# Low passes one group later, sums by an accumulating DMA, wider splits, nine fp32 tiles instead of eleven, a ring of eight

**Trace summary.** One profiled execution on the slowest core, in us unless ns is written; L12 is line 12 of the kernel. 1 busy time (PEld: TensorE's weight loads), 2 busy tenths in 40 slices (PEclk: granted clock), 3 DMA queues, 4 the chain that ended last, 5 costly groups with the idle time before them and its releaser, 6 DMA issues. The chain is left out here.

```text
span 560.3 us, 7782 instructions
## 1 busy us (share of the span) xinstructions
PE 554.9 (99%) x2013; PEld 377.5 (67%) x2013; DVE 534.8 (95%) x484; ACT 388.4 (69%) x517; POOL 514.9 (92%) x336
## 2 busy tenths in 40 slices
PE   8999999999999999999999999999999999999997
PEld 3455677777776777777767767676676766767664
DVE  4689999999999999999999999999999999999985
ACT  2355786967769686786967769586786957768552
POOL 2287999999999999999999999999999999999995
PEclk9999999999999999999999999999999999999999
DMA  8996992936739184581927639194582927530001
GB/s 315 425 412 239 425 418 78 369 120 254 271 102 369 53 340 184 191 333 59 366 99 275 249 122 361 47 354 163 212 312 75 368 82 287 220 134 17 2 1 37
DMA packets 21103, 122.41 MB, mean 218 GB/s; under 512 B 2400, under 2 KB 3552, under 8 KB 8928
## 3 DMA queue, kind: packets, MB, share of 16 engines
q1 hardware_dynamic: 21088, 122.24, 57.1%
HBM read 121.70 MB, written 0.52 MB: 218 GB/s over the span
## 5 line engine op out<-in xcount | busy, mean ns | idle before, releaser
L593 POOL TENSOR_TENSOR zl<-z,zh 128x512 fp32r<-128x512 f32 (+1 forms) x273 | 461.5, 1735 | 16.8 <-ACT zh L472 16.6
L384 DVE TENSOR_TENSOR z<-xb,h_in 128x1024 f32<-128x1024 f32 x259 | 304.8, 1214 | 9.2 <-ACT h_in L530 4.1
L472 ACT ACTIVATE zh<-z 128x512 fp32r<-128x512 f32 (+1 forms) x273 | 214.6, 796 | 105.1 <-DVE z L384 93.4
L696 PE MATMUL acc<-zl,wh 128*128 128x512 f32 x531 | 247.1, 521 | 0.1
L696 PE MATMUL acc<-zh,wh 128*128 128x512 f32 x546 | 212.9, 394 | 0.0
L696 PE MATMUL acc<-zh,wl 128*128 128x512 f32 x500 | 196.7, 393 | 0.0
L696 PE MATMUL acc<-z,wn 128*128 128x512 f32 x334 | 170.3, 591 | 0.0
L696 PEld LDWEIGHTS acc<-zh,wh 128*128 128x128 f32 x546 | 102.8, 188 | 57.6 <-issue 31.7
L696 PEld LDWEIGHTS acc<-zl,wh 128*128 128x128 f32 x531 | 99.3, 188 | 56.5 <-issue 33.4
L472 ACT ACTIVATE zh<-zv 128x1024 fp32r<-128x1024 f32 (+1 forms) x91 | 87.2, 958 | 38.8 <-DVE zv L384 37.7
L696 PEld LDWEIGHTS acc<-zh,wl 128*128 128x128 f32 x500 | 93.7, 187 | 22.7 <-issue 0.5
(11 more groups left out here) (36 smaller groups left out, 85.9 us busy)
## 6 DMA issues: line engine op xcount, KB each, us to landing
xb<-in_x_rows SPq DMA_DIRECT2D x80, 1024.0 KB, 5.0
xr<-in_xr_rows SPq DMA_DIRECT2D x15, 1024.0 KB, 5.3
xr<-in_xr_rows SPq DMA_DIRECT2D x16, 768.0 KB, 4.5
x<-in_x_rows SPq DMA_DIRECT2D x16, 256.0 KB, 3.5
xb<-in_w SPq DMA_DIRECT2D x2, 768.0 KB, 12.4
xr<-in_xr_rows SPq DMA_DIRECT2D x2, 512.0 KB, 5.2
xb<-in_w SPq DMA_DIRECT2D x2, 512.0 KB, 10.3
xb<-in_w0a SPq DMA_DIRECT2D x1, 448.0 KB, 5.0
```

Source lines behind the costliest of these rows:

```text
L384: dve.tensor_tensor(to, xs[0:rw, t0:t0 + n, :], h[layer][0:rw, :].unsqueeze(1).to_broadcast([rw, n, B]), ALU.mult).then_inc(z_made, 1)
L472: act.activation(zh[0:rw, zh_at(i, s):zh_at(i, s) + k, :], src, ACT.Copy).then_inc(zh_ready, 1)
L593: pool.tensor_tensor(zl[0:rw, slot, 0:p, :], z[0:rw, slot, 0:p, :], hi.bitcast(F32), ALU.subtract).then_inc(pool_split, 1)
L696: mm = pe.matmul(into[:], w, zz, start=first and m == 0, stop=last and m == len(parts) - 1)
```

**Starting point.**

- median of three runs: 561.9 us
- profiled execution: 562.05 us
- its span: 560.3 us
- granted TensorE clock, mean: 0.999
- TensorE busy (PE): 554.9 us, 99%
- VectorE busy (DVE): 534.8 us, 95%
- GpSimd busy (POOL): 514.9 us, 92%
- ScalarE busy (ACT): 388.4 us, 69%
- DMA: 122.41 MB, mean 218 GB/s

**Computes.**

```python
def _cin(x, Ws, bs):
    F0 = x.shape[1]
    h = x
    outs = []
    n = len(Ws)
    for i, (W, b) in enumerate(zip(Ws, bs)):
        L = W.shape[-1]
        Fk = h.shape[1]
        Wr = W.reshape(F0, Fk, L)
        z = jnp.einsum('bfd,bgd->bfgd', x, h)
        cur = jax.nn.relu(jnp.einsum('bfgd,fgl->bld', z, Wr) + b[None, :, None])
        if i != n - 1:
            h = cur[:, :L // 2]
            direct = cur[:, L // 2:]
        else:
            direct = cur
        outs.append(direct)
    return jnp.concatenate(outs, axis=1).sum(-1)
```

**Change tried.** Five things change together:

- On TensorE, the zl passes of a group are issued after the zh and native passes of the next group of the same layer; the last group of a stage issues its own at once. Native tiles now come after the zh passes of their group.
- The two adds of GpSimd per iteration become one DMA that GpSimd issues and that adds `direct` to `sums` in memory (each now one tile of two rows of 512).
- GpSimd splits four pairs of neighbouring groups with one instruction each (2 + 1 tiles), VectorE forms four pairs of groups with one instruction each.
- Groups 3 and 7 of layer 2 are wholly split, so 9 tiles of an iteration instead of 11 stay native.
- The ring of products has 8 groups instead of 12; zh has two places for each of its 8 groups instead of alternately two and one.

```diff
-RING = 12
+RING = 8
...
-       2: [PP, PN, VV, PN, PP, PN, VV, PN, PN, PS]}
+       2: [PP, PN, VV, PP, PP, PN, VV, PP, PN, PS]}
...
+SUM_LATE = STEP[1, 7]
+LAYER_ENDS = (A_LAST, B_LAST, C_LAST)
+TOGETHER = (1, 5, 18, 21)
+SPLIT_TOGETHER = (6, 8, 12, 18)
...
-    return slot // 2 * 3 + slot % 2 * 2
+    return GROUP * slot
...
-        zh = sb("zh", [P, HIGHS // 2 * 3, B], F32R)
+        zh = sb("zh", [P, HIGHS * GROUP, B], F32R)
...
+        direct = sb("direct", [P, 2, B], F32)
+        sums = sb("sums", [P, 2, B], F32)
+        direct01, direct2, sum01, sum2 = direct[:, 0, :], direct[:, 1, :], sums[:, 0, :], sums[:, 1, :]
...
-            def make(i, s, par):
...
-                over = groups_over(i, s)
+                over = groups_over(i, s + many - 1)
+                if many > 1:
+                    assert slot + many <= RING and n == GROUP == tiles_of(layer, g + 1) and STEPS[s + 1] == (layer, g + 1, off)
+                    assert mix(i, s)[0] == mix(i, s + 1)[0] == 0
+                    n = many * GROUP
...
-                    to = z[0:rw, slot, 0:n, :]
+                    to = z_rows[0:rw, GROUP * slot:GROUP * slot + n, :]
...
-                                  ALU.mult).then_inc(z_made, 1)
+                                  ALU.mult).then_inc(z_made, many)
...
-                    make(i, s, par)
+                    both = not (isinstance(i, int) and (i < 1 or i == D - 1))
+                    if both and s in TOGETHER:
+                        make(i, s, par, 2)
+                    elif not (both and s - 1 in TOGETHER):
+                        make(i, s, par)
...
-                if layer == 1:
-                    act.wait_ge(added01, i + 1)
+                if layer == 1 and not (isinstance(i, int) and i < 1):
+                    act.wait_ge(summed, 16 * i)
...
-                if p == 0:
+                slot, many = slot_of(i, s), 1
+                if p == 0 or s in SPLIT_TOGETHER:
                     return
+                if s - 1 in SPLIT_TOGETHER:
+                    assert mix(i, s - 1) == PP and slot > 0
+                    p, slot, many = p + GROUP, slot - 1, 2
                 pool.wait_ge(zh_ready, rounded_over(i, s))
-                hi = zh[0:rw, zh_at(i, s):zh_at(i, s) + p, :]
-                pool.tensor_tensor(zl[0:rw, slot, 0:p, :], z[0:rw, slot, 0:p, :], hi.bitcast(F32),
-                                   ALU.subtract).then_inc(pool_split, 1)
...
-                pool.wait_ge(acc_read[2], i)
-                pool.wait_ge(added2, i)
-                pool.tensor_tensor(sum2[:], sum2[:], direct2[:], ALU.add).then_inc(added2, 1)
-
-            def add_first(i):
-
-                pool.wait_ge(acc_read[1], i + 1)
-                pool.wait_ge(acc_read[0], i + 2)
-                pool.wait_ge(added01, i + 1)
-                pool.tensor_tensor(sum01[:], sum01[:], direct01[:], ALU.add).then_inc(added01, 1)
+                at = zh_at(i, s - many + 1)
+                pool.tensor_tensor(zl_rows[:, GROUP * slot:GROUP * slot + p, :], z_rows[:, GROUP * slot:GROUP * slot + p, :],
+                                   zh[:, at:at + p, :].bitcast(F32), ALU.subtract).then_inc(pool_split, many)
...
+                    due = s == (SUM_LATE if number and i == 1 else 1) and not (number and i < 1)
+                    if due:
+                        pool.wait_ge(acc_read[0], i + 1)
+                        pool.wait_ge(acc_read[1], i)
+                        if number and i == 1:
+                            pool.wait_ge(added01, 1)
+                            pool.wait_ge(added2, 1)
+                        else:
+                            pool.wait_ge(acc_read[2], i - 1)
+                            pool.wait_ge(summed, 16 * (i - 1))
                     split_products(i, s)
-                    if s == 1 and not (number and i < 1):
-                        add_first(i - 1)
-                    if s == B_LAST + LAG[2] + 1 and not (number and (i < 1 or i == D - 1)):
-                        add_last(i)
+                    if due:
+                        pool.dma_start(sums[:], direct[:], accum_op=ALU.add).then_inc(summed, 16)
 
...
+                if split and s != C_LAST:
+                    pe.wait_ge(zh_ready, rounded_over(i, s))
+                    for k in range(split):
+                        t = GROUP * g + k
+                        at, hi = SPLIT[layer, t], zh[:, zh_at(i, s) + k, :]
+                        pe.matmul(into[:], wh[:, at, :], hi, start=first and k == 0, stop=False)
+                        if not (layer and t == HALF):
+                            pe.matmul(into[:], wl[:, at, :], hi, start=False, stop=False)
+                if split == 0:
+                    pe.wait_ge(z_made, groups_over(i, s))
+                for k in range(split, n):
                     t = GROUP * g + k
                     if from_stage(i, s):
                         d = Q if (layer, t) == (0, 6) else H if layer and t == HALF else P
...
+                        d, w = P, wn[:, NATIVE[layer, t], :]
+                    mm = pe.matmul(into[:], w, z[0:d, slot, k, :], start=first and k == 0, stop=last and split == 0 and k == n - 1)
+                if split == 0:
+                    mm.then_inc(group_used, 1)
+
+            def lows(i, s):
+                layer, g, _ = STEPS[s]
+                v, p, _ = mix(i, s)
+                if v:
+                    pe.wait_ge(vect_split, vect_over(i, s))
+                elif p:
+                    pe.wait_ge(pool_split, pool_over(i, s))
+                else:
+                    return
+                for k in range(v + p):
+                    lo = zh[:, zh_at(i, s) + k, :] if s == C_LAST else zl[:, slot_of(i, s), k, :]
+                    mm = pe.matmul(bank(i, s)[:], wh[:, SPLIT[layer, GROUP * g + k], :], lo,
+                                   start=False, stop=s in LAYER_ENDS and k == v + p - 1)
...
+                waiting = None
                 for s in steps_of(i):
-                    group(i, s)
+                    heads(i, s)
+                    if waiting is not None:
+                        lows(i, waiting)
+                    waiting = s
+                    if s in LAYER_ENDS or s == STEP[2, ORDER[TAIL - 1]]:
+                        lows(i, s)
+                        waiting = None
+                assert waiting is None
```

More of the change, by code:

```diff
@@ L63 @@
 STEADY = 1
-HIGH, WHOLE, LOW = range(3)
+SUM_LATE = STEP[1, 7]
+LAYER_ENDS = (A_LAST, B_LAST, C_LAST)
+TOGETHER = (1, 5, 18, 21)
+SPLIT_TOGETHER = (6, 8, 12, 18)
 assert len(STEPS) % RING == 0 == len(STEPS) % HIGHS
@@ L128 @@
         assert _v + _p + _n == tiles_of(_layer, _t // GROUP)
-        assert _v + _p <= 2 - STEP[_layer, _t // GROUP] % 2
         _to = SPLIT if _t % GROUP < _v + _p else NATIVE
@@ L229, in cin_kernel @@
         zv = pb("zv", [P, 2, B])
+        z_rows = z[:].rearrange("p s k b -> p (s k) b")
+        zl_rows = zl[:].rearrange("p s k b -> p (s k) b")
         stage = xb[1][:].rearrange("p t (a l) -> p (t a) l", l=L)
@@ L247, in cin_kernel @@
         acc_read = {n: sem(f"acc{n}_read") for n in (0, 1, 2)}
-        added01, added2 = sem("added01"), sem("added2")
+        added01, added2, summed = sem("added01"), sem("added2"), sem("summed")
         blank_ready, cleared, less_ready = sem("blank_ready"), sem("cleared"), sem("less_ready")
@@ L354, in _, with make @@
         def _(dve):
-            def make(i, s, par):
+            def make(i, s, par, many=1):
                 layer, g, off = STEPS[s]
@@ L364, in make @@
                 elif layer == 0:
-                    dve.wait_ge(xr_in[g // XLOAD], 16 * (i + 2))
+                    for q in range(g // XLOAD, (g + many - 1) // XLOAD + 1):
+                        dve.wait_ge(xr_in[q], 16 * (i + 2))
                     if g == 0:
@@ L370, in make @@
                     nth = (i + off) // 2 if isinstance(i, int) else (i + off - (par + off) % 2) // 2
-                    dve.wait_ge(x_in[(par + off) % 2][g // XLOAD], 16 * (nth + 1))
+                    for q in range(g // XLOAD, (g + many - 1) // XLOAD + 1):
+                        dve.wait_ge(x_in[(par + off) % 2][q], 16 * (nth + 1))
                     if g == 0:
@@ L411, in iteration @@
                     split(i, s)
-            dve.memset(sum01[:], 0.0).then_inc(cleared, 1)
-            dve.memset(sum2[:], 0.0).then_inc(cleared, 1)
+            dve.memset(sums[:], 0.0).then_inc(cleared, 1)
             folded, first = stage_at(0, 0), STEP[0, 0]
@@ L433, in _ @@
             dve.wait_ge(group_used, groups_over(D - 1, A_LAST))
-            dve.wait_ge(added01, D)
+            dve.wait_ge(summed, 16 * (D - 1))
             dve.scalar_tensor_tensor(sum01[H:L, :], acc[1][H:L, :], less[H:L, 1:2], sum01[H:L, :],
@@ L437, in _ @@
             dve.wait_ge(group_used, groups_over(D - 1, B_LAST))
-            dve.wait_ge(added2, D - 1)
             dve.scalar_tensor_tensor(sum2[:], acc[2][:], less[:, 2:3], sum2[:], ALU.max, ALU.add).then_inc(added2, 1)
```

(55 more changed lines are left out.)

**Predicted.** TensorE was taken to bound the period of 33.48 us; 0.36 us saved per period gives 33.12, some 31 tiles make 5.6 us over the run. Most of it was expected to arrive: 557.3 us, range 554.5 to 565.0.

**Outcome.** The edit cost 1.3% of the run time.

The kernel after takes 569.38 us (median of four runs, 568.88 to 569.53) against 561.6 us before (four runs, 560.82 to 562.2): a ratio of 1.0134, 95% interval 1.0121 to 1.0146. It is slower by 7.8 us; the forecast was 557.3 us.

The account below looks back on a forecast made before the run.

Parts of the forecast that it names:

- TensorE bounds the steady state: Steady period: TensorE busy for all 33.48 us; splitting two third-layer fp32 tiles saves 0.36 us per period, giving 33.12.
- GpSimd at 31.9 us plus the DMA's issue: GpSimd per period: 31.9 us plus one unpriced DMA issue; up to 1.2 us free, over 1.5 us lengthens the period.
- VectorE just under 33.1 us: VectorE per period: four joined products save about 0.07 us each, keeping it just under 33.1 us.
- The step that failed: VectorE's joined products save 0.07 us each; its smaller lead from the ring of eight and later slots may cost some gain, unsized.
- slack at the ends of layers: Waits that gather at the ends of layers get slack from the cost of ring and later low passes; no size given.
- The strongest way to the other side: DMA issue holds GpSimd about 2 us, period near 33.95, time near 569 us; slower by over 0.3% had chance 0.19.

**Why the prediction was wrong.**

The main cause of the slower time is one joined product. VectorE forms groups 3 and 4 of layer 2 (steps 21 and 22) in one instruction of 2.29 us, which in the ring of eight also waits 0.32 us for a slot. Made with two instructions, everything else as changed, the kernel took 562.54 us instead of 569.38: 6.8 of the 7.8 us between the change and the kernel before (561.6). Both products come at its end, ScalarE rounds the first of them 1.2 us later, does its relus and the rounding of the second behind that, and GpSimd's last split of the iteration starts 1.0 us later. TensorE waits for that split, and its passes behind it come 0.58 and 0.36 us late in turn; the period was 33.70 us with the joined product and 33.18 without it.

Point by point:

- The forecast said that TensorE bounds the steady state and would save 0.36 us per period by splitting two of eleven fp32 products. Right, nearly in size: with the joined product taken apart the mean period was 33.18 us against 33.51 before (0.33), and with eleven fp32 products again TensorE's own period went from 33.17 to 33.49 (0.32).
- It put GpSimd at 31.9 us plus the DMA's issue, with 1.2 us to spare for it. Right: 32.89 us busy, of which the issue is 0.87.
- It put VectorE just under 33.1 us, with 0.07 us saved for each joined product. Right within 0.1 us: 33.14 us busy in the kernel after, 33.08 in 33.18 with the pair apart, and 0.06 us for each joined product.
- The step that failed: it took the joined products as a saving of 0.07 us each and let the ring of eight and the later zl passes "cost some of the gain", without a number, with slack at the ends of layers against it. By the run with the pair apart that term was 0.52 us per period (33.70 less 33.18), more than the whole gain of 0.36. A sum of busy times does not hold it. The rows to look at were ScalarE's: in that order the relus that open the next layer stand behind the rounding of the joined product.
- Of that term, with a ring of twelve and the product still joined, 0.32 of the 0.52 us came back (period 33.38 us), the size of the slot wait; the other 0.20 stayed. That run makes room by letting remainders of the weights of layer 2 share places, so layer 2 is computed with wrong remainders. Without the joined product nothing of the term is left, even with the ring of eight. That the later zl passes make the slot late is read from the trace and was not run.
- It had no term for the start. The first adding DMA is issued at 60.3 us among loads that fill the DMA engines, and lands after 10.7 us instead of 4.5; ScalarE's relu waits 4.1 us for it, and iteration 1 ends 3.8 us later relative to its begin. The waits and the landing in the kernel after:

```profile
ACT h_in L493 <- DMA sums<-direct: 4.1, 1, 4.1
```

```profile
DMA to landing us min/median/max: 4.5/4.5/10.7
```

Issued six steps earlier it left VectorE waiting 2.4 us for a load instead, and the time fell by only 1.0 us, hardly beyond the spread of those runs (with the pair apart by 1.6, and the wait was 2.5). With GpSimd adding that first sum itself, and the pair apart, it fell by 1.9 us to 560.64. The rest went into TensorE's wait for splits behind the add.
- It had no term for the end. In the last 34 us GpSimd splits ten times without a gap and TensorE waits for it, so the two fp32 products that are now split gain nothing there. Of the 1.5 us lost at the end, the pair apart gave back 1.3 (52.8 to 51.6 us from the last relu of layer 2), and going back to eleven fp32 products only another 0.2.

```profile
533.29 28.03 POOL L607 TENSOR_TENSOR zl<-z,zh 128x1536 fp32r<-128x1536 f32 x10 [1.05 <-ACT zh L483]
```

- The strongest way to the other side was named at 569 us, and 569.4 us came, but not by it: it had the DMA's issue hold GpSimd for 2 us, and the issue took 0.87. The agreement of the numbers is chance.

With the pair apart, the best two forms of the first sum give 560.6 and 560.9 us, 0.2% under the kernel before and not to be told apart. The remaining 3.3 us to the forecast lie mostly at the start and the end. With the add on GpSimd, ScalarE's fifth copy of `x3` (there is one in each period) still stands 1.7 us later than before, the eleven periods behind it gain 3.4 us, and the stretch from the last copy to the end takes 0.6 us longer, where the forecast counted TensorE's saving and GpSimd sets the pace. What the later zl passes, the joined splits and the other three joined products do by themselves was not run.

**What to carry to other kernels.**

Where three engines are full to within 2%, a longer instruction is not only a saving of its fixed cost: its first half comes out as late as its second, and everything in order behind it on the next engine moves with it. Before joining two instructions, find the engine that reads the first half and what stands behind that read; join where it only feeds work, not where a relu or another opener of the next stage queues behind it. And a DMA that a later instruction must wait for is priced at the busiest moment at which it is issued, not at its median.

**What the runs showed of the hardware.**

The adding DMA of 128 rows of 4 KB (two rows of 512 fp32) holds GpSimd for 0.87 us (median of 15). The start of the next split stands 0.61 us after its own, and the splits behind it are recorded 0.2 to 0.3 us longer until GpSimd next idles, without the distance of their starts growing.

On the DMA engines it costs twice what its bytes say: 7.87 MB of it took 7.3% of the 16 engines' span, 0.93% per MB, where the plain loads took 56.6% for 122.10 MB, 0.46% per MB. While the first one runs beside full loads, the moved bytes drop at an unchanged share. One window each of the kernel before and of the kernel after (the last two columns are the DMA share and GB/s):

```profile
65.00:68.00 3.00, 3.00 (x14) 2.15 (x12) 3.00 (x3) 2.38 (x4) 3.00 (x3) 1.00 1.00 418
```

```profile
65.00:68.00 3.00, 3.00 (x13) 2.48 (x14) 3.00 (x4) 1.66 (x2) 3.00 (x2) 1.00 1.02 298
```

It landed after 4.5 us in the median. The Trainium skill, "DMA: Bandwidth & Descriptors", section "Anatomy of one DMA — SWDGE (gpsimd) path", fits a DMA that GpSimd issues as about 2.0 us plus its bytes over 436 GB/s; for 0.52 MB that is an estimate of 3.2 us. The trace does not agree for a DMA that adds: 4.5 us where the engines have room, 10.7 us where they are full.

By the distances of their starts a split of one tile takes 1.25 us, of two 2.36, of three 3.47, so joining saves about 0.14 us each time, against 0.06 us for a join on VectorE (two products of 1.13 us against one of 2.20).
